# The sums over the experts in a fused FFN-attention-FFN kernel: from GpSimd and VectorE to VectorE alone

### What does this kernel compute?

```python
def ffn(x, Wg, W1, b1, Wo, bo):                  # x: (4, 1024, 128), 8 experts, H = 256
    scores = softmax(x @ Wg.T)                   # top 2 experts of each token
    val, idx = top_k(scores, 2)
    comb = one_hot(idx) weighted with val / (val.sum() + 1e-9)   # (..., 8), six of eight are 0
    out = 0
    for e in range(8):
        a, b = split(x @ W1[e].T + b1[e], 2)     # 256 and 256 columns
        out += ((a * sigmoid(b)) @ Wo.T + bo) * comb[..., e]
    return out

x = x + 0.5 * ffn(layernorm(x))
x = x + attention(layernorm(x))                  # causal, one head, with its own layernorm and Wfc
x = x + 0.5 * ffn(layernorm(x))
```

### What does the change do?

The three adds a row for rows 0 to 10 run on VectorE as `tree r e`, each 128x512, also for rows 0 and 1, and `g_total` runs on VectorE for every row. GpSimd keeps the subtractions at the start, the reciprocal square roots, four residual adds and the additions of bias. Two semaphores for the totals become one. The stage table of VectorE has `tree` at beats that are mostly one to three after those at which GpSimd had its adds.

```diff
-TOTAL_DVE = [2, 3, 4, 5, 6, 7, 11]
-TOTAL_POOL = [r for r in range(ROWS) if r not in TOTAL_DVE]
...
 DVE_STAGES:
+    20: "resid 0, tree 0 2",
+    21: "lg 2, tree 1 2",
+    22: "top 2, tree 0 4",
+    23: "tree 1 4",
+    24: "below 2, tree 0 6, g_total 0",
+    25: "tree 1 6, g_total 1",
...
+    28: "tree 3 2, w1 2, choose 2, tree 2 2",
+    29: "w2 2, tree 2 4",
+    30: "tree 3 4, w3 2, tree 2 6, g_total 2",
...
+    32: "tree 3 6, g_total 3, resid 2",
...
+    83: "tree 9 2",
+    84: "lg 6, tree 9 4",
+    85: "top 6, below 6, tree 9 6, g_total 9",
...
+    90: "w6 6, tree 10 2",
+    91: "tree 10 4",
+    92: "last 1, tree 10 6, g_total 10",
...
 POOL_STAGES:
-    7: "sums 2",
-    13: "sums 4",
-    19: "sums 6, g_total 0, tile_sums 2 2, g_total 1",
...
-    87: "tile_sums 10 6, g_total 10, resid 9, resid 10, resid 11",
+    87: "resid 9, resid 10, resid 11",
...
 GpSimd's functions:
-            def sums(e):
-            def tile_sums(r, e):
-            def g_total(r):
...
 VectorE's functions:
+            def tree(r, e):
+
+                g = gated[:, r % G_RING]
+                dve.wait_ge(gated_done, beat_of(r, e + 1) + 1)
+                if RAW_E[r] and (e == 2 or RAW_E[r] > e):
+
+                    dve.wait_ge(scaled_done, RAW_BEATS.index((r, min(RAW_E[r], e + 2) - 1)) + 1)
+                if e > 2:
+                    chain.after("tree", r, e - 2)
+                chain.step(dve.tensor_tensor(g[:, 0:2, :], g[:, 0:2, :], g[:, e:e + 2, :], ALU.add), "tree", r, e)
+
             def g_total(r):
...
-                    dve.wait_ge(sums_done, TOTAL_DVE.index(r) + 1)
+                    chain.after("tree", r, E - 2)
```

More of the change, by code:

```diff
@@ L267 @@
     18: "xT 2",
[L268 to L271, removed]
+    20: "resid 0, tree 0 2",
[4 more added lines that the diff above has]
+    25: "tree 1 6, g_total 1",
     26: "resid 1, places 2",
     27: "w0 2",
-    28: "w1 2, choose 2",
-    29: "w2 2",
-    30: "w3 2",
+    28: "tree 3 2, w1 2, choose 2, tree 2 2",
+    29: "w2 2, tree 2 4",
+    30: "tree 3 4, w3 2, tree 2 6, g_total 2",
     31: "w4 2, w5 2, w6 2",
-    32: "resid 2",
-    36: "g_total 2, fin 0",
+    32: "tree 3 6, g_total 3, resid 2",
+    36: "tree 4 2, fin 0",
     37: "resid 3, resid 4, fin 1, a_stat 0",
-    40: "a_mean 0, g_total 3, fin 2",
+    38: "tree 4 4",
+    40: "tree 4 6, g_total 4, a_mean 0, fin 2",
     41: "resid 5, a_norm 0",
     43: "fin 3, a_stat 1",
-    44: "a_mean 1",
+    44: "tree 5 2, a_mean 1",
     45: "a_norm 1",
+    46: "tree 5 4",
     47: "bfc",
[2 rows of a table removed]
[2 rows of a table added]
     51: "resid 6",
[1 row of a table removed]
[1 row of a table added]
     53: "y_mean 0, fin 4",
[3 rows of a table removed]
[3 rows of a table added]
     59: "f_norm 3, y_mean 1, y_norm 1",
[3 rows of a table removed]
[4 rows of a table added]
     65: "w3 3, rows 2, a_norm 4, y_stat 2, w4 3",
@@ L325 @@
     -1: "f_rs 0, sub 1, sub 2, sub 3, f_rs 1, sub 4, sub 5, sub 6, sub 7, wl 5, wl 6, f_rs 2, wl 7",
-    7: "sums 2",
-    13: "sums 4",
-    19: "sums 6, g_total 0, tile_sums 2 2, g_total 1",
[L329 to L353, removed]
-    87: "tile_sums 10 6, g_total 10, resid 9, resid 10, resid 11",
+    31: "a_rs 0",
+    39: "a_rs 1",
+    51: "add_bfc 0, y_rs 0, add_bfc 1",
+    53: "a_rs 2",
+    55: "f_rs 3, y_rs 1",
+    63: "a_rs 3, f_rs 4, add_bfc 2, a_rs 4, y_rs 2, f_rs 5",
+    67: "y_rs 3",
+    69: "add_bfc 3",
+    71: "f_rs 6, resid 8",
+    87: "resid 9, resid 10, resid 11",
 }
@@ L384, in stages_of, with summed @@
         yield (name, *map(int, args))
[L387 to L392, removed]
+def summed(eng, r, totals):
+    eng.wait_ge(totals, r + 1)
 def run_stages(table, beat, stages):
@@ L517, in build_program @@
             sem, "f_stat f_rs f_xn below_done sig_done comb_done".split())
-        h_done, gate_done, gated_done, sums_done, total_pool, total_dve, bo_done, resid_done, scaled_done = map(
-            sem, "h_done gate_done gated_done sums_done total_pool total_dve bo_done resid_done scaled_done".split())
+        h_done, gate_done, gated_done, total_done, bo_done, resid_done, scaled_done = map(
+            sem, "h_done gate_done gated_done total_done bo_done resid_done scaled_done".split())
         a_stat, a_rs, a_xn, max_done, y_stat, y_rs, y_xn, xb_done = map(
@@ L651, in _ @@
             pool.wait_ge(setup_pool, 3)
-            stages = {"f_rs": f_rstd_of, "a_rs": a_rstd_of, "y_rs": y_rstd_of, "sub": sub, "wl": w_low, "sums": sums,
-                      "tile_sums": tile_sums, "g_total": g_total, "resid": residual, "add_bfc": add_bfc}
+            stages = {"f_rs": f_rstd_of, "a_rs": a_rstd_of, "y_rs": y_rstd_of, "sub": sub, "wl": w_low, "resid": residual, "add_bfc": add_bfc}
             for b in range(-1, len(BEATS)):
@@ L804, in gT @@
             def gT(r):
-                summed(pe, r, total_pool, total_dve)
+                summed(pe, r, total_done)
                 to = begin("gT", r)
@@ L1110, in gate_products @@
                 if r >= G_RING and e == 0:
-                    summed(dve, r - G_RING, total_pool, total_dve)
+                    summed(dve, r - G_RING, total_done)
                 if e < RAW_E[r]:
@@ L1150, in g_total @@
                     dve.wait_ge(written[BANK["gT", r - G_RING]], USE["gT", r - G_RING] + 1)
-                dve.tensor_tensor(g_sum[:, r % G_RING, :], parts[:, 0, :], parts[:, 1, :], ALU.add).then_inc(total_dve, 1)
+                dve.tensor_tensor(g_sum[:, r % G_RING, :], parts[:, 0, :], parts[:, 1, :], ALU.add).then_inc(total_done, 1)
             def residual(r):
@@ L1250, in _ @@
                       "a_norm": a_normalise, "max": maximum, "both": both_max, "total": total, "inv": invert,
-                      "rows": rows, "last": last_pair, "g_total": g_total, "resid": residual,
+                      "rows": rows, "last": last_pair, "tree": tree, "g_total": g_total, "resid": residual,
                       "y_stat": y_statistics, "y_mean": y_mean, "y_norm": y_normalise, "x2": add_fc}
```

### Where does the old version spend its time?

How to read it: one execution, slowest core, us unless ns; L and a number is a source line. 1 busy time by engine, 2 the same in 40 slices (tenths; PEclk the granted TensorE clock), 3 DMA queues, 4 the chain that set the end, 5 groups by cost and what they waited for, 6 DMA issues and landing times.

```text
span 146.4 us, 2901 instructions; the slowest of 8 cores (143.5 to 146.4 us)
## 1 busy us (share of the span) xinstructions
PE 118.6 (81%) x542; PEld 88.7 (61%) x542; DVE 108.4 (74%) x373; ACT 86.4 (59%) x225; POOL 76.4 (52%) x101
## 2 busy tenths in 40 slices
PE   5759839999696879998959598965996798979744
PEld 2258627886484448876728474843764686568443
DVE  0268997699799989978574696953895299998941
ACT  4033544787776444424959635399568987678420
POOL 3236872464189991579354446650222167867900
PEclk9999985799999999999999999999999999999968
DMA  4999970000000000000000000000000000000011
GB/s 84 197 302 323 318 265 1 2 4 0 0 4 0 0 0 0 7 2 0 0 0 0 4 0 0 0 2 0 4 2 0 2 0 2 0 4 4 0 36 36
DMA packets 2321, 5.89 MB, mean 40 GB/s; under 512 B 256, under 2 KB 1024, under 8 KB 2304
## 3 DMA queue, kind: packets, MB, share of 16 engines
q1 hardware_dynamic: 2304, 5.71, 13.5%
HBM read 5.45 MB, written 0.26 MB: 39 GB/s over the span
## 4 chain that ended last, share of the span: by engine, by line
PE 40%; issue 21%; DVE 17%; ACT 12%; DMA 5%; POOL 2%; DVEq 1%; SPq 1%; ACTq 0%; POOLq 0%
PE h L778 10%; PE h L779 8%; PE h L780 8%; DMA w_raw<-w 5%; ACT gate L752 5%; DVE gated L1121 3%; DVE w_l L953 2%; ACT L752 2%; PE bank_S L888 2%; PE bank_S L818 1%; DVE gated L1115 1%; ACT L745 1%; ACT w_raw L745 1%; DVE g_sum L1151 1%; DVE chosen L1058 1%
## 5 line engine op out<-in xcount | busy, mean ns | idle before, releaser
L778 PE MATMUL h<-w_h,xT_h 128*128 128x512 f32 x96 | 43.3, 451 | 6.4 <-DVE gated L1121 2.9
L752 ACT ACTIVATE gate<-h 128x256 f32<-128x256 f32 x96 | 35.4, 382 | 17.6 <-PE h L780 17.0
L615 POOL TENSOR_TENSOR gated<-gated 128x512 f32<-128x512 f32 x27 | 34.6, 1284 | 12.8 <-ACT gated L724 6.1
L779 PE MATMUL h<-w_l,xT_h 128*128 128x512 f32 x96 | 39.1, 407 | 0.0
L780 PE MATMUL h<-w_h,xT_l 128*128 128x512 f32 x96 | 38.9, 405 | 0.0
L1121 DVE SCALAR_TENSOR_TENSOR gated<-h,comb,gate 128x256 f32<-128x256 f32 x56 | 25.4, 471 | 6.2 <-ACT gate L752 5.9
L778 PEld LDWEIGHTS h<-w_h,xT_h 128*128 128x128 f32 x96 | 19.0, 198 | 12.5 <-issue 9.8
L780 PEld LDWEIGHTS h<-w_h,xT_l 128*128 128x128 f32 x96 | 18.8, 196 | 4.6
L779 PEld LDWEIGHTS h<-w_l,xT_h 128*128 128x128 f32 x96 | 18.9, 197 | 2.2
L1115 DVE TENSOR_TENSOR gated<-h,gate 128x256 f32<-128x256 f32 x40 | 16.1, 415 | 4.6 <-ACT gate L752 4.6
L724 ACT ACTIVATE gated<-gated,comb 128x256 f32<-128x256 f32 x34 | 16.5, 504 | 3.8 <-DVE comb_sum L1105 3.6
(11 more groups left out here) (200 smaller groups left out, 221.0 us busy)
## 6 DMA issues: line engine op xcount, KB each, us to landing
w_raw<-w SPq DMA_DIRECT2D x8, 512.0 KB, 10.2
params_rows<-params SPq DMA_DIRECT2D x1, 641.0 KB, 15.2
ident_x<-x SPq DMA_DIRECT2D x1, 256.0 KB, 13.6
out<-ident_x SPq DMA_DIRECT2D x4, 64.0 KB, 1.6
ident_x<-x SPq DMA_DIRECT2D x1, 200.0 KB, 2.8
ident_x<-x SPq DMA_DIRECT2D x1, 128.0 KB, 9.8
```

What stands on the lines that cost most here:

```text
L615: ins = pool.tensor_tensor(g[:, 0:2, :], g[:, 0:2, :], g[:, e:e + 2, :], ALU.add)
L752: act.activation(gate[:, b % RING, :], h_bank[b % RING][:, H:2 * H], ACT.Sigmoid).then_inc(gate_done, 1)
L778: pe.matmul(dst, a_h, b_h, start=True, stop=False)
L779: pe.matmul(dst, a_h, b_l, start=False, stop=False)
```

### How long did it take before?

| | before |
|---|---|
| median of 3 runs | 148.53 us (147.91 to 148.8) |
| span of the profiled execution, slowest core | 146.4 us (the cores: 143.5 to 146.4) |
| PE (TensorE) busy | 118.6 us, 81% |
| DVE (VectorE) busy | 108.4 us, 74%, 373 instructions |
| ACT (ScalarE) busy | 86.4 us, 59% |
| POOL (GpSimd) busy | 76.4 us, 52%, 101 instructions |
| chain that ended last | PE 40%, issue 21%, DVE 17%, ACT 12%, DMA 5%, POOL 2% |

### Faster or slower?

New time over old: 1.086, so slower.

| | before | after |
|---|---|---|
| median of 4 runs each | 148.67 us (147.91 to 149.36) | 161.67 us (160.69 to 161.85) |
| ratio | | 1.086, 95% interval 1.081 to 1.091 |
| span of the profiled execution, slowest core | 146.4 us | 159.1 us |
| VectorE busy | 108.4 us, 373 instructions | 115.3 us, 411 instructions |
| GpSimd busy | 76.4 us | 31.6 us |

A forecast was written before the change was run, and what follows sets the result against it. No engine was taken to bound the whole span, with VectorE fullest in the first rows; about 2 us lost there against 2 to 3 us back from shorter holds gave 148.0 us, range 144.5 to 151.5 us.

The forecast's parts named there:

- The busy time: On VectorE: 21.5 us of adds less an estimated 15 us of holding by GpSimd, net about 6 us more work.
- about 15 us in which GpSimd holds VectorE: Estimated excess time of VectorE's normalisations, residuals, weights and final adds beside GpSimd's adds: 15 us.
- from busy time to time: Of VectorE's 6 us more work, about 2 us lost in the first rows, 2 to 3 us regained from shorter holds.
- where it has room: The rest of VectorE's new work falls where it has free time, such as 4.5 us between 58 and 75.
- What comes back: Shorter holds of VectorE in attention's chain and in the last row return 2 to 3 us.
- Where the loss lies: Between 40 and 58 us VectorE gets 2 to 3 us more work with 1 us free; about 2 us lost.
- relief and new work were to cancel: Near the end, VectorE's new adds and its relief from GpSimd's holds cancel, for about nothing.
- The forecast's way to the other side: Adds of 0.6 us before gated products delay bank releases; a third of 33 showing, less relief, gives about 152 us.

### Why was the prediction wrong?

The forecast was 148.0 us, 144.5 to 151.5 us; the kernel took 161.67 us.

**The busy time was right.** The forecast had VectorE's busy time rise by about 6 us: 21.5 us of adds, less about 15 us in which GpSimd holds VectorE. It rose from 108.4 to 115.3 us, by 6.9. With the adds left out it is 95.3 us, so the 33 adds bring 20.0 us (their durations sum to 22.6, less the overlaps); the five more final adds bring an estimated 1.7, and so an estimated 14.8 us of holding went away (108.4 - 95.3 + 1.7). Residuals fell from 554 to 342 ns, attention's normalisations from 672 to 343.

**The step that failed is the one from busy time to time.** Of the net 6 us of work only about 2 were to show, in the first rows; the rest was to go "where it has room", and 2 to 3 us of relief were to cancel what showed. The main cause of the slowdown is that an add costs nearly its whole length almost wherever it stands. With row 7's last two additions moved one beat ahead the changed kernel took 157.88 us with its 33 adds and 137.82 without them: 20.1 us, 0.61 us an add (0.55 by the start times of the gated products alone), where an add of 0.69 us adds about 0.61 to busy time. VectorE was idle for 43.8 us, over a quarter of the span, but 8.8 us of that lie in the first 12 us and 21.2 between 75 and 125, where attention waits for ScalarE and TensorE and only 6 of the 33 adds stand. Each add stands in VectorE's fixed order before a gated product that frees a PSUM bank for TensorE: TensorE's wait for the weighted products rose from 2.9 to 7.7 us. The sums of rows 4 to 7, among attention's steps, hid a fifth of it (0.48 us an add), those of rows 0 to 3 and 8 to 10 next to nothing (0.61 and 0.58). Except for row 7's sum no other places were tried, so it is open whether an order exists in which the adds cost less.

**What comes back was far too small.** The forecast allowed 2 to 3 us for the holds that lay on the chain that ended last. With all adds left out the kernel is 11.0 us faster than with them on GpSimd, for 13.1 us less of VectorE's busy time. Adds on GpSimd that nobody reads cost 14.6 us, for 15.5 us more of it, so nearly all of that holding shows in the time as well. The two errors did not cancel: 20.1 - 11.0 is about 9.0 us, which is what the changed kernel with row 7's sum in time loses (157.88 against 148.85).

**A term was missing: about 3.8 us for the place of one sum.** The forecast priced the adds and not what each now stands behind. Row 7's last add and final add stand behind attention's row total, which waits for ScalarE's exponentials, while TensorE wants the sum next; TensorE stood still for 4.3 us. Moving the two instructions one beat ahead gave 3.8 us back (161.67 to 157.88).

**Where the loss lies was half right.** The forecast put about 2 us of loss between 40 and 58 us, with VectorE busy for 17.04 of 18. With only rows 0 to 3 summed on VectorE the kernel took 151.81 us against 148.85, 3.0 us more, near that estimate. With only rows 4 to 10 it took 158.91, 10.1 us more, where nothing was to be lost. Near the end relief and new work were to cancel; there, over the last 20 beats, the changed kernel fell a further 2.8 us behind.

**The forecast's way to the other side** named the right mechanism, adds before products that free a bank, and priced it at a third of the adds; it was nearly all of them, and its 152 us was too low.

**The holds, and which engine should add.** In the kernel before, with the adds on GpSimd, the weighted products that read `h` from PSUM and `gate` from SBUF take 471 ns, and 473 with the adds on VectorE, while a residual, which reads SBUF, takes 554 against 342. The Trainium skill, "SBUF — State Buffer", section "Who interferes with whom", has GpSimd and VectorE share one pair of ports: a VectorE instruction with two SBUF inputs and a GpSimd instruction that reads SBUF exclude each other, as do a VectorE instruction in a two-port mode and one of GpSimd; whichever comes second waits until the first is through. A VectorE instruction with at most one SBUF input outside those modes does not contend. The traces agree with this for the products and the residuals. An add of 128x512 takes GpSimd 1284 ns and VectorE 686. The Trainium skill, "GPSIMD Engine Reference", section "4.1 Engine selection", prefers VectorE for elementwise adds, as GpSimd is about 2 times slower with two inputs. The ratio is borne out; the choice is not, in this kernel: for the work of one such add GpSimd costs the kernel 0.33 us (11.0 over 33, the three wide adds counted double), VectorE 0.61, and here the measurement decides.

### What carries over to other kernels?

Price a piece of work on an engine by what stands behind it in that engine's order, not by the engine's idle share over the span: here idle time in other stages hid little of it. A helper engine that holds the main one still pays as long as its holds cost less than the work itself (here 11 us against 20). When an instruction moves to another engine's list, look at what it now stands behind and who waits for it next; one sum behind one wait cost about 3.8 us, nearly a third of the loss.

### What did the runs show of the hardware beyond what I expected?

A small instruction can be held as long as a large one: a weight instruction of 128x16 took 2.17 us beside GpSimd's add of 128x1024 in the kernel before, and 0.17 us in the changed kernel. In both cases below, from the kernel before, VectorE's instruction ends within 0.1 us of GpSimd's add (start, duration), so the length of the hold was what was left of GpSimd's instruction:

```profile
34.86 2.37 POOL L603 TENSOR_TENSOR gated<-gated 128x1024 f32<-128x1024 f32 x1 [2.42 <-ACT gated L724]
35.09 2.17 DVE L1102 SCALAR_TENSOR_TENSOR comb<-exp_top,z_inv 128x16 f32<-128x16 f32 x1
...
119.94 1.29 POOL L615 TENSOR_TENSOR gated<-gated 128x512 f32<-128x512 f32 x1
...
120.08 1.24 DVE L997 TENSOR_SCALAR w_raw<-w_raw,y_mean_var,y_rstd 128x128 f32<-128x128 f32 x1 [0.21 <-POOL y_rstd L566]
```

A wait of TensorE cost more than itself here, by its clock. Busy time by stretch in the changed kernel around the wait for row 7's sum (columns: TensorE matmuls and weight loads, VectorE, ScalarE, GpSimd, each with its instructions; granted clock; DMA):

```profile
99.00:105.00 6.00, 4.02 (x21) 2.74 (x21) 3.95 (x16) 3.77 (x6) 1.87 (x5) 1.00 0.00 0
105.00:109.00 4.00, 0.00 (x0) 0.00 (x0) 1.91 (x8) 2.29 (x4) 0.00 (x0) 0.67 0.00 0
109.00:113.00 4.00, 3.87 (x14) 3.40 (x15) 0.40 (x3) 2.72 (x7) 0.00 (x0) 0.50 0.00 0
113.00:117.00 4.00, 3.97 (x26) 3.37 (x26) 3.35 (x23) 1.65 (x6) 0.91 (x3) 0.98 0.03 8
```

And at the end of the kernel that has row 7's sum one beat earlier:

```profile
151.00:155.00 4.00, 3.62 (x14) 3.20 (x14) 0.84 (x4) 0.38 (x1) 0.00 (x0) 0.57 0.11 33
```

TensorE ran nothing from 105 to 109; the granted clock then stands at 0.50, which is 1.2 GHz, and between 109 and 113 it gets 14 matmuls done, against 26 between 113 and 117 at 0.98; the first of `h` takes 0.78 us, and 0.48 before the wait. At the end of the second kernel, after a wait of 2.2 us for the last sum, the clock is 0.57 as well. Without the adds that last wait is 0.7 us, and the clock over the last 7.2 us was 1.00; with the adds on GpSimd the wait is 1.8 us and the clock over the last 7.4 us was 0.77.
